# First layer: norms in four sets of eight heads, denominators read out by ScalarE, one output map per query, first projection behind 17 queries

## The edit

Four norm sets in place of three (the first half's sixteen heads are now two sets of eight). The denominators are read out of PSUM, with the constant added, by ScalarE in place of VectorE. Output maps 0 to 7 follow queries 4 to 11 one by one. The first projection stands behind query 16, not 19, and the loop has 15 queries in place of 12. The norms, inversions and parts are placed anew.

```diff
--- before.py
+++ after.py
@@ -40,10 +40,11 @@
 LO_BY_POOL = ((0, 1, 0, 1), (0, 1, 1, 1))
 EXP_RING = 5
 RING = 4
-AHEAD0 = H0 + 4
+AHEAD0 = H0 + 1
+EARLY = 15
 LOOK = 3
 
-NORM_SETS = [(0, (0, 1, 2, 3)), (1, (0, 1)), (1, (2, 3))]
+NORM_SETS = [(0, (0, 1)), (0, (2, 3)), (1, (0, 1)), (1, (2, 3))]
 
 
 E0, S0, R0 = 8, 8, 8
@@ -254,7 +255,7 @@
 
 
         def query_home(i):
-            return (2, 3, 4, 6, 7)[i % 5] if i < AHEAD0 else (0, 1, 7)[(i - AHEAD0) % 3]
+            return (2, 3, 4, 6, 7)[i % 5] if i < EARLY else (0, 1, 7)[(i - EARLY) % 3]
 
         def factor_home(i):
             return 2 + (i + 1) % 3
@@ -489,7 +490,7 @@
 
             def norm_set_of(i):
                 X, n = divmod(i, H0)
-                return 0 if X == 0 else 1 + n // (H0 // 2)
+                return 2 * X + n // (H0 // 2)
 
             def factor(i):
 
@@ -759,25 +760,19 @@
             for i in range(3):
                 query(i)
             state()
-            for i in range(3, H0):
+            for i in range(3, EARLY):
                 query(i)
                 if i == 6:
                     constant_sums()
-                if i in (4, 6, 8, 10):
-                    output_map(i // 2 - 2)
-                if i in (9, 12, 15):
-                    norm(0, i // 3 - 3)
-            output_map(4)
+                if 4 <= i < 4 + PAIRS0:
+                    output_map(i - 4)
+                if i in (7, 10):
+                    norm(0, i // 3 - 2)
+            norm(1, 2)
+            factor(0)
+            query(15)
+            factor(1)
             query(16)
-            norm(0, 3)
-            output_map(5)
-            query(17)
-            query(18)
-            output_map(6)
-            factor(0)
-            query(19)
-            factor(1)
-            output_map(7)
             factor(2)
             for i in range(HALVES * H0):
                 project(i)
@@ -785,10 +780,12 @@
                     factor(i + LOOK)
                 if i + AHEAD0 < HALVES * H0:
                     query(i + AHEAD0)
-                if i in (1, 5):
-                    norm(1, i // 4)
-                if i in (9, 13):
-                    norm(2, i // 4)
+                if i == 0:
+                    norm(1, 3)
+                if i in (5, 8):
+                    norm(2, i // 3 - 1)
+                if i in (12, 16):
+                    norm(3, i // 4 - 1)
                 if i == 19:
                     turn_x1(0)
                 if i == 21:
@@ -887,6 +884,13 @@
                 act.wait_ge(m_done, p + 1)
                 act.activation(m_hi[:, p, :], bank_a[p % 2][:, :], ACT.Copy).then_inc(m_hi_ready, 1)
 
+            def denominators(n_set):
+
+                act.wait_ge(norm_done, n_set + 1)
+                if n_set:
+                    act.wait_ge(rn_ready, 2 * n_set)
+                act.activation(den[:, :], bank_n[:, 0:TH], ACT.Copy, bias=DEN_EPS).then_inc(den_ready, 1)
+
             def factor_hi(n_set):
 
                 act.wait_ge(rn_ready, 2 * (n_set + 1))
@@ -1029,27 +1033,20 @@
             act.activation(kvT[:, :], bank_a[0][:, :], ACT.Copy).then_inc(kvT_ready, 1)
             split_queries(3)
             query_cap(3)
-            for i in range(3, H0):
-                if i + 1 < H0:
-                    query_cap(i + 1)
+            for i in range(3, EARLY):
+                query_cap(i + 1)
                 query_exp(i)
-                if i in (3, 5, 7, 9):
-                    map_hi(i // 2 - 1)
-            map_hi(4)
+                if 4 <= i < 4 + PAIRS0:
+                    map_hi(i - 4)
+                if i == 11:
+                    denominators(0)
+                if i == 13:
+                    factor_hi(0)
+            scaled_hi(0)
             query_cap(16)
+            query_exp(15)
+            scaled_hi(1)
             query_exp(16)
-            map_hi(5)
-            query_cap(17)
-            query_exp(17)
-            factor_hi(0)
-            query_cap(18)
-            query_exp(18)
-            map_hi(6)
-            query_cap(19)
-            scaled_hi(0)
-            query_exp(19)
-            map_hi(7)
-            scaled_hi(1)
             scaled_hi(2)
             for i in range(HALVES * H0):
                 if i + AHEAD0 < HALVES * H0:
@@ -1058,14 +1055,14 @@
                     scaled_hi(i + LOOK)
                 if i + AHEAD0 < HALVES * H0:
                     query_exp(i + AHEAD0)
-                if i == 7:
-                    factor_hi(1)
-                if i == 13:
+                if i in (1, 9, 17):
+                    denominators(i // 8 + 1)
+                if i in (3, 11, 19):
+                    factor_hi(i // 8 + 1)
+                if i == 14:
                     act.wait_ge(q_done, HALVES * H0)
                     act.wait_ge(place_in, 16)
                     act.activation(whole(place), place_raw, ACT.Copy).then_inc(place_ready, 1)
-                if i == 15:
-                    factor_hi(2)
                 if i == 19:
                     x1T_out(0)
                 if i == 20:
@@ -1158,11 +1155,8 @@
             def invert(n_set, part):
 
                 tok = slice(part * P, (part + 1) * P)
-                if part == 0:
-                    dve.wait_ge(norm_done, n_set + 1)
-                    if n_set:
-                        dve.wait_ge(parts_ready, n_set)
-                    dve.tensor_scalar(den[:, :], bank_n[:, 0:TH], DEN_EPS, None, ALU.add).then_inc(den_ready, 1)
+                if part == 0 and n_set:
+                    dve.wait_ge(parts_ready, n_set)
                 dve.wait_ge(den_ready, n_set + 1)
                 dve.reciprocal(rn[:, tok], den[:, tok]).then_inc(rn_ready, 1)
 
@@ -1425,29 +1419,24 @@
                     cp = dve.tensor_copy(dst[:, LO_ROW * r:LO_ROW * r + (J0 - 1) * 33 + 1:33], bank_a[1][:, g:g + 1].broadcast_to([P, J0]))
             cp.then_inc(ksel_ready, 1)
             constant_products()
-            for i in range(3, H0):
+            for i in range(3, EARLY):
                 query(i)
-                if i == 5:
+                if i == 6:
                     dve.wait_ge(fsum_done, 1)
                     dve.tensor_copy(fconst[:, :], bank_n[:, 0:W0]).then_inc(fconst_ready, 1)
                     dve.wait_ge(fconst_ready, 1)
-                if i in (4, 6, 8, 10):
-                    map_lo((i - 4) // 2)
-            map_lo(4)
+                if 4 <= i < 4 + PAIRS0:
+                    map_lo(i - 4)
+                if i in (11, 12):
+                    invert(0, i - 11)
+                if i == 13:
+                    parts(0)
+            scale(0)
+            query(15)
+            scale(1)
+            scaled_lo(0)
             query(16)
-            invert(0, 0)
-            invert(0, 1)
-            map_lo(5)
-            query(17)
-            parts(0)
-            query(18)
-            scale(0)
-            map_lo(6)
-            scale(1)
-            query(19)
-            scaled_lo(0)
             scale(2)
-            map_lo(7)
             for i in range(HALVES * H0):
                 if i + LOOK < HALVES * H0:
                     scale(i + LOOK)
@@ -1455,20 +1444,24 @@
                     scaled_lo(i + 2)
                 if i and i + AHEAD0 - 1 < HALVES * H0:
                     query(i + AHEAD0 - 1)
-                if i in (6, 7):
-                    invert(1, i - 6)
-                if i == 8:
+                if i in (2, 3):
+                    invert(1, i - 2)
+                if i == 4:
                     parts(1)
+                if i in (9, 10):
+                    invert(2, i - 9)
+                if i == 12:
+                    parts(2)
+                if i in (17, 18):
+                    invert(3, i - 17)
                 if i == 15:
                     residual(0)
                 if i == 16:
                     merge(1, half_tiles(0))
-                if i in (13, 14):
-                    invert(2, i - 13)
                 if i == 18:
                     normalize(1, 0, xf, x, range(0, TPH), x1_ready)
-                if i == 17:
-                    parts(2)
+                if i == 19:
+                    parts(3)
                 if i == 22:
                     projections(0)
                 if i == 23:
```

## What the kernel has to compute

```python
# layer 0, attention part (x: 4 x 512 x 256; 16 heads of 128, 4 key/value heads)
q = x @ Wq.T + bq; k = x @ Wk.T + bk; v = x @ Wv.T + bv      # k, v repeated over 4 heads
sq = elu(q) + 1; sk = elu(k) + 1
kv = einsum('bhsd,bhse->bhde', sk, v)
qkv = einsum('bhsd,bhde->bhse', sq, kv)
norm = einsum('bhsd,bhd->bhs', sq, sk.sum(axis=2))
attn = qkv / (norm[..., None] + 1e-6)
x = layernorm(x + attn.reshape(b, s, H * D) @ Wo.T)
# then: gated low-rank update + layernorm; softmax attention with 16 heads of 16
# + layernorm; mixture of 8 experts, top 2 + layernorm
```

## The kernel as it stood

| | before |
|---|---|
| time, median of 3 runs | 204.95 us (204.7 to 205.15) |
| span of the profiled execution (slowest core) | 203.1 us (cores 198.6 to 203.1) |
| TensorE (PE) busy | 168.6 us, 83% |
| VectorE (DVE) busy | 128.0 us, 63% |
| ScalarE (ACT) busy | 101.3 us, 50% |
| chain of waits, share by engine | PE 61%, DVE 18%, ACT 7%, issue 6%, DMA 4% |
| output map on TensorE (L486), in the chain | 0.86 us |
| norm of four heads on TensorE (L471), in the chain | 0.57 us |
| cap, exponential, map to SBUF on ScalarE (L868, L872, L888) | 473, 409, 596 ns each |
| query, map rest, scaling on VectorE (L1151, L1156, L1178) | 479, 675, 410 ns each |
| denominators out of PSUM on VectorE (L1165), 3 times | 417 ns each |
| half a reciprocal on VectorE (L1167), 6 times | 940 ns each |
| the two parts of the factors (L895 on ScalarE, L1171 on VectorE), 3 times | 507 and 537 ns each |

### Profiler output for the unedited kernel

The page is one execution under the profiler, slowest core; times in us unless marked ns, Lnnn a source line. Parts: engine busy times, 40 slices in busy tenths (PEclk is TensorE's granted clock), DMA queues, the critical chain, the costliest instruction groups (busy, mean ns, idle before and its releaser), DMA issues.

```text
span 203.1 us, 3343 instructions; the slowest of 8 cores (198.6 to 203.1 us)
## 1 busy us (share of the span) xinstructions
PE 168.6 (83%) x1126; PEld 139.9 (69%) x1126; DVE 128.0 (63%) x354; ACT 101.3 (50%) x239; POOL 50.7 (25%) x50
## 2 busy tenths in 40 slices
PE   7298799999789999869778786799999998865760
PEld 5176599977678888769667675568897775544740
DVE  0188845756974696973948357784517896168763
ACT  2158366877666575444310176445537678631120
POOL 1007928991022125661621100120000000011011
PEclk9859999999999999987999799555559999999699
DMA  6999974600000000000000000000000000000001
GB/s 156 288 228 286 292 247 158 260 6 0 0 0 0 3 0 3 0 0 3 3 0 0 0 0 3 0 2 0 5 2 0 8 2 3 2 3 0 0 0 52
DMA packets 5715, 10.23 MB, mean 50 GB/s; under 512 B 1852, under 2 KB 3268, under 8 KB 5572
## 3 DMA queue, kind: packets, MB, share of 16 engines
q1 hardware_dynamic: 5412, 8.99, 14.3%
q10 hardware_dynamic: 288, 1.05, 2.1%
HBM read 9.71 MB, written 0.26 MB: 49 GB/s over the span
## 4 chain that ended last, share of the span: by engine, by line
PE 61%; DVE 18%; ACT 7%; issue 6%; DMA 4%; POOL 1%; SPq 0%; POOLq 0%; DVEq 0%; ACTq 0%
PE bank L455 11%; PE bank L516 7%; PE bank L637 5%; DMA xT<-in_xT 4%; PE bank L660 4%; PE bank L675 4%; PE bank L607 4%; PE bank L587 3%; PE bank L486 2%; PE bank L719 2%; PE bank L471 2%; DVE sk L1138 2%; PE bank L531 2%; PE bank L421 2%; PE bank L438 2%
## 5 line engine op out<-in xcount | busy, mean ns | idle before, releaser
L1288 DVE TENSOR_REDUCE nmax<-bank 128x2 f32<-128x512 f32 x32 | 21.3, 687 | 9.2 <-PE bank L637 8.7
L357 POOL TENSOR_TENSOR ln_rstd<-ln_var,half 128x2 f32<-128x2 f32 (+1 forms) x8 | 5.2, 649 | 87.6 <-DVE ln_var L135 87.6
L345 POOL TENSOR_TENSOR s_lo<-sq,s_hi 128x256 fp32r<-128x256 f32 x20 | 14.8, 741 | 40.4 <-ACT s_hi L902 40.4
L516 PE MATMUL bank<-m_hi,s_lo 128*128 128x256 f32 x64 | 20.0, 313 | 5.0 <-ACT s_hi L902 3.3
L868 ACT ACTIVATE eq<-bank,bq_neg 128x256 f32<-128x256 f32 x32 | 15.2, 474 | 15.2 <-PE bank L455 14.6
L902 ACT ACTIVATE s_hi<-sq 128x256 fp32r<-128x256 f32 x32 | 13.1, 414 | 15.7 <-DVE sq L1178 15.7
L1178 DVE TENSOR_TENSOR sq<-sq,bank 128x256 f32<-128x256 f32 x32 | 12.9, 410 | 12.0 <-PE bank L500 11.9
L964 ACT ACTIVATE probs<-bank 128x512 f32<-128x512 f32 x32 | 18.1, 595 | 3.9 <-PE bank L660 3.4
L1151 DVE SCALAR_TENSOR_TENSOR sq<-bank,bq,eq 128x256 f32<-128x256 f32 x32 | 15.2, 479 | 7.2 <-ACT eq L872 7.0
L455 PE MATMUL bank<-xT_hi,wq_lo 128*128 128x256 f32 x64 | 19.3, 301 | 0.0
L516 PE MATMUL bank<-m_lo,s_hi 128*128 128x256 f32 x64 | 18.6, 290 | 0.0
(11 more groups left out here) (195 smaller groups left out, 427.2 us busy)
## 6 DMA issues: line engine op xcount, KB each, us to landing
sq<-in_wqT SPq DMA_DIRECT2D x4, 512.0 KB, 10.5
wo<-in_woT SPq DMA_DIRECT2D x1, 2048.0 KB, 14.7
raw<-in_wqkv SPq DMA_DIRECT2D x1, 768.0 KB, 4.2
raw<-in_win SPq DMA_DIRECT2D x1, 648.0 KB, 5.5
sq<-in_wkT ACTq DMA_DIRECT2D x1, 512.0 KB, 4.2
xT<-in_xT SPq DMA_DIRECT2D x2, 256.0 KB, 7.9
sq<-in_wvT ACTq DMA_DIRECT2D x1, 512.0 KB, 7.4
x<-in_x SPq DMA_DIRECT2D x1, 512.0 KB, 8.4
```

The source lines that it names most:

```text
L345: pool.tensor_tensor(s_lo[:, i % RING, :], sq[:, n, half_tokens(X)], s_hi[:, i % RING, :].bitcast(F32), ALU.subtract).then_inc(s_lo_ready[ ...
L516: mm = pe.matmul(bank_y[X][:, t * D:(t + 1) * D], lhs, rhs, start=n == 0 and m == 0 and t == 0, stop=n == H0 - 1 and m == 2, skip_group_ch ...
L1288: dve.tensor_reduce(nmax[:, u // 4, :, u % 4], bank_s[u % 2][:, :].rearrange("p (t n) -> p t n", t=TPH), AX.X, ALU.max, negate=True).then_ ...
```

## A guess before measuring

TensorE was taken to bind the main loop, VectorE once the queries are used up. Projection 15 about 1.7 us earlier, less 0.7 us for the last reciprocals, gave -1.0 us: 203.9 us, range 201.8 to 206.2.

## Timing with the edit

New time over old: 1.0751, so slower.

The changed kernel takes 220.59 us (median of 6 runs, 219.17 to 229.07), the kernel before 205.14 us in the same series. The ratio is 1.0751 with a 95% interval of 1.0689 to 1.0813: 7.5% slower. Some executions on all eight cores run in a slower state, at a lower clock on some of them; the ratio is of the undisturbed runs alone, which leaves out two of the changed kernel's (229.07 and one of 220.87 us).

The account below looks back on a forecast made before the run.

Parts of the forecast that it names:

- The first projection 3.2 us earlier: Ahead of the loop: with three queries and one norm fewer first, projection 0 starts near 54.7 us, 3.2 us earlier.
- End of map 7 at 48.3 us: Ahead of the first projection: starting point of the count, 49.82 less five queries (3.5) and a norm (0.57), plus three maps (2.6).
- Three queries in the loop give back 2.1 us, but steps 12 to 14 carry them: In the loop: three more queries cost 2.1 us, but fall where TensorE idled; projection 15 comes about 1.7 us earlier.
- The fourth reciprocals take back 0.7 us of the first half's normalization: On VectorE: the last reciprocal pair stands behind the first half's residual, ahead of its normalization, and takes back 0.7 us.
- The other side, 206.0 us: ScalarE (1.48 us per query with map, TensorE 1.56) lags, first parts come 2 us later: about 206.0 us; slower had 0.27.

## Review

### Why the prediction was wrong

I forecast 203.9 us, 1 us faster, in a range up to 206.2. It took 220.59 us, 15.45 us more than the kernel before. Two steps failed: that the first projection would start 3.2 us earlier (it started 3.9 us later, counted from the key/value state), and that moving three queries behind projections 12 to 14 would cost 1.5 us up to projection 15 (it cost 9.2).

**The main cause.** The change moved three queries from ahead of the first projection to behind projections 12 to 14. With 20 queries ahead again and all else of the change kept, the kernel took 211.44 us: 9.2 of the 15.45 us (the ratio to the kernel before fell from 1.0751 to 1.0263). The moved queries opened two holes in TensorE's work, both made by the order of other engines' lists. The larger one: GpSimd waits for the last query, then zeroes a buffer for 3.51 us, and has the remainder of head 15 (the low part of its split input) behind that. With the last query three steps later TensorE stood idle 4.36 us ahead of projection 15. Cutting the zeroing in quarters behind later steps took the kernel to 215.77 us. The smaller one: ScalarE had its cap of query 15 ahead of the exponential of query 14, while query 15 had come to stand behind the first factor on TensorE. Putting these two right, and VectorE's first remainder ahead of its query 15, took it to 217.04 us. Both edits together gave 213.48 us, and took 9.0 us of the 13.1 us that the changed kernel loses up to the first residual. They leave a third hole of 2.90 us, ahead of the first factor, which TensorE had partly filled with the moved queries before.

**Step by step.**

- *The first projection 3.2 us earlier.* Wrong, by 7.1 us: the stage from the key/value state to the first projection took 29.4 us in place of 25.5. I summed the durations from the end of map 7 (denominators, two reciprocals, parts, factor, scaling, split, 6.4 us) as if each began when its input was ready. In the trace 11.8 us pass from 49.49 to 61.28 us. The norm of the first eight heads was done at 47.71 us, but ScalarE's list comes to the denominators at 51.39, 3.7 us later: what four sets win by being ready early, their place in the list gave away. Moving them, with VectorE's reciprocals, two queries earlier shortened the stage by 1.2 us in a kernel with 20 queries ahead. Of the 5.4 us over my sum, 1.9 pass before the denominators begin. The larger part comes later: factor 0 starts at 55.36 and projection 0 5.9 us behind it, in place of 3.4 us once the lists around query 14 are put right, and there at the lower clock.
- *End of map 7 at 48.3 us.* 1.7 us too early, counted from the end of the state. TensorE idled 0.78 us ahead of the first norm, which waits for VectorE's read-out of the constants (done at 40.72 us, the norm began at 40.82), and 0.51 us ahead of a map. I had no term for either.
- *Three queries in the loop give back 2.1 us, but steps 12 to 14 carry them.* Wrong. From the first projection to the first residual I had forecast 1.5 us more, and the traces have 9.2. On the slowest cores the way from projection 0 to 14 grew from 23.6 to 27.5 us, with the lower clock in its first 3 us, and the step from 14 to 15 from 1.7 to 6.1 us. Missing was the question of who waits for the *last* query. I had seen the zeroing as GpSimd work and never asked when it may start. In the kernel before it starts at 78.92 us with no idle time ahead, which reads as harmless. But the last query had ended only at 78.86, and the 3.5 us did not even fit under the three projections that had no query behind them: TensorE was idle for 0.63 us ahead of projection 15, behind the remainder that the zeroing held back. Part of the idle time that I wanted to fill was made by the zeroing, and it moved with the last query.
- *The fourth reciprocals take back 0.7 us of the first half's normalization.* The size is near, and that may be luck: from the first residual to the last projection the time grew by 0.8 us, but with 20 queries ahead and the reciprocals in the same place by only 0.3 (22.8 against 22.5). With these reciprocals behind the normalization the wait moved to factor 24 and the stage stayed (22.7 us). What they cost is not told apart.
- *Each idle stretch costs its own length.* It was a tacit step, and too low. A query behind the 2.90 us of idle time took 1.29 us and not 0.70. That is the lower of TensorE's two levels, 1.2 in place of 2.4 GHz: the granted clock was 0.71 from 50 to 60 us, with TensorE idle ahead of its fall. By the Trainium skill, "TensorE: Matmul & The Clock Gate", Part 1, an idle or cold TensorE runs at 1.2 GHz and a busy one at 2.4, set by how busy it has been of late; the trace agrees here, since matmuls of one shape follow each other at 0.12 us ahead of the hole and at 0.21 behind it.
- *The other side, 206.0 us.* I had put the danger in ScalarE's load, which would make the first parts late. ScalarE keeps up with one map per query: from 34 to 51 us it is idle for 0.3 to 1.9 us ahead of each cap. The danger was in order, not in load, and it was far larger.

By the Trainium skill, "Perfetto Trace Analysis", Tensor Engine Instruction, ScalarE, VectorE and GpSimd take their instructions in strict order. The trace agrees: GpSimd stood idle from 85.3 to 90.5 us with the remainder's input ready from 87.8 us.

**What stays open.** With 20 queries ahead the other parts still cost 2.0 to 2.7% in three variants (ratios 1.0263, 1.0201 and 1.0266; all three intervals lie above 1). In the first of them 1.9 us of it lie ahead of the first projection and 1.5 us between that and the first residual. Part of it is seen: query 17 waits 2.0 us for its bank, and TensorE waits 0.54 us for factor 8 and 0.79 us for factor 16; the kernel before has no wait at any of the three. None of the other parts was undone alone, so what one map per query costs, and what the fourth set costs, is not told apart.

### What to carry to other kernels

Before work is moved later in one engine's list, look in every other list for waits on its *last* element, and for what stands behind those waits: a wait that shows no idle time in the profile may be met by a tenth of a microsecond, as here, where the last query was done 0.06 us ahead of the zeroing. A chain summed from durations is a lower bound; its real length is set by where each list comes to it, so write down for each link what stands ahead of it on its engine and what that waits for. When a profile shows "issue" ahead of a matmul, look at the timelines of the engines that feed its operands.

### What the runs showed of the hardware

A hole of 2.90 us in TensorE's work cost more than itself: at the lower clock the six matmuls of a query took 1.29 us in place of 0.70. With a second hole of 2.35 us behind it the clock stayed low up to 64.0 us, 8.6 us after the end of the first; with the second hole gone it was back 5.5 us after that. Holes of 1.13 and 0.97 us in the kernel before cost nothing more. A hole of 2.0 us ahead of query 17 was followed by one query at full speed and then by matmuls at 0.21 us each, from 59.2 to 62.5 us, on one kernel's slowest core, and by full speed throughout on another's, so its price is not fixed. Later, between 125 and 160 us, the eight cores of one execution of the kernel before had granted clocks from 0.66 to 0.80, and their last stage took 91.6 to 96.0 us with the same instructions. A gain of 1 us can't be read from the slowest core's total there, only from the stage where it was made.
